# A mixture-of-experts layer on one core: all down products from split halves, with the down product two steps later

## The edit

All three down products of an expert are made from split halves. The down product of step `n` moves from step `n + 1` to step `n + 2`, the gate halves are made two steps ahead, and the held halves grow from four to five, the ring shrinks from 12 slots to 10, and units are loaded in a new order. The overflow down product puts each block of output columns on a band of 32 partitions, with 16 matmuls of 128 columns in place of four of 512, summed in PSUM; ScalarE weighs it in one instruction and VectorE's four-step sum is gone. Its rows are scattered as quarters of a row, and the lists hold quarter indices for them. The scatter comes one expert earlier.

```diff
-MORE = 4
-SPLIT = (2,)
-HELD = 4
+MORE = 2
+HELD = 5
 ...
-            if kind == GATE:
-                return 3 * n - 1 if n else 0
-            if kind == UPPER:
-                return 3 * n if n else 1
-            return min(3 * n + 4, 3 * NP - 1)
+            if kind == DOWN:
+                return min(3 * n + 6, 2 * NP + n)
+            return max(3 * n - 2, 2 * n) + kind
 ...
-            for n in range(NP + 1):
+            for n in range(NP + 2):
                 SPLITS += [(GATE, n), (UPPER, n)] if n < NP else []
-                SPLITS += [(DOWN, n - 1)] if n >= 1 and (n - 1) % NB in SPLIT else []
+                SPLITS += [(DOWN, n - 2)] if n >= 2 else []
 ...
 ScalarE, step n:
-                    if n + 1 < NP:
-                        high(GATE, n + 1)
+                    if n + 1 < NP:
+                        high(UPPER, n + 1)
                     silu(n)
                     if b == 1 and e + 1 < NE:
                         tokens_high(e + 1)
+                        tokens_over(e + 1)
+                    if n >= 1:
+                        high(DOWN, n - 1)
+                    silu_over(n)
+                    if n + 2 < NP:
+                        high(GATE, n + 2)
                     if n >= 1:
                         copy_turned(n - 1)
-                    if b == 1 and e + 1 < NE:
-                        tokens_over(e + 1)
-                    if n + 1 < NP:
-                        high(UPPER, n + 1)
-                    if b in SPLIT:
-                        high(DOWN, n)
-                    silu_over(n)
 ...
 VectorE, step n:
                     if n + 1 < NP:
-                        low(GATE, n + 1)
-                    if b == 1 and e >= 1:
-                        weigh_over(e - 1)
+                        low(UPPER, n + 1)
                     if b == 1 and e + 1 < NE:
                         tokens_low(e + 1)
-                    if n >= 1 and (n - 1) % NB in SPLIT:
+                    if n >= 1:
+                        low(DOWN, n - 1)
+                    product(n)
+                    product_over(n)
+                    if n + 2 < NP:
+                        low(GATE, n + 2)
+                    if n >= 1:
                         turned_low(n - 1)
-                    product(n)
-                    if n + 1 < NP:
-                        low(UPPER, n + 1)
-                    if b in SPLIT:
-                        low(DOWN, n)
-                    product_over(n)
 ...
 TensorE, over_down:
-                        pe.matmul(overdown_ps[32 * j:32 * j + 32, :], GTo[:, n % 2, j, :], unit(i)[:, j * D:(j + 1) * D],
-                                  start=(b == 0), stop=(b == NB - 1), skip_group_check=True)
+                        for c in range(4):
+                            pe.matmul(overdown_ps[32 * c:32 * c + 32, :], GTo[:, n % 2, j, :],
+                                      unit(i)[:, j * D + c * P:j * D + (c + 1) * P], start=(b == 0 and j == 0),
+                                      stop=(b == NB - 1 and j == G - 1), skip_group_check=True)
 TensorE, down: the plain branch goes
-                    else:
-                        for j in range(G):
-                            last = pe.matmul(down_ps, GT[n % 2][:, j, :], unit(i)[:, j * D:(j + 1) * D],
-                                             start=(b == 0 and j == 0), stop=False)
 TensorE, step n:
-                        if n >= 1:
-                            turn(n - 1)
                         uppers_of(n)
                         if n >= 1:
-                            with pe.If((now if b >= 1 else before) < 1):
-                                over_down(n - 1)
-                            down(n - 1)
+                            turn(n - 1)
+                        if n >= 2:
+                            with pe.If((now if b >= 2 else before) < 1):
+                                over_down(n - 2)
+                            down(n - 2)
```

More of the change, by code:

```diff
@@ L666, in program @@
         view4 = xn_dram.rearrange("t (k d) -> (t k) d", k=G)
+        out4 = out.rearrange("t (k d) -> (t k) d", k=G)
         def gather(pool, e):
@@ L992, in read_lists @@
                     lister.then(dve.tensor_tensor(kp, over(slot[:, :]), kp, ALU.subtract))
+                    lister.then(dve.tensor_scalar(kp[:, 1, :], kp[:, 1, :], float(G), quarter[:, 0:1], ALU.mult, ALU.add))
                     dve.tensor_copy(lists[:, 1, es, :].rearrange("p e w -> p w e"), kp).then_inc(list_ready, 1)
@@ L1029, in _ @@
                     if n == FIRST + 3:
+                        lister.then(dve.scalar_tensor_tensor(slot[:, 1:2], quarter[:, 0:1], -32.0, slot[:, 1:2], ALU.mult, ALU.add))
                         read_lists(0, 4)
@@ L1193, in program @@
             WL = sb("e_WL", [P, HELD, UNIT], F32R)
-            GTh = sb("e_GTh", [P, G, P], F32R)
-            GTl = sb("e_GTl", [P, G, P], F32R)
+            GTh = sb("e_GTh", [P, 2, G, P], F32R)
+            GTl = sb("e_GTl", [P, 2, G, P], F32R)
             XEh = sb("e_XEh", [P, 2, G, P], F32R)
@@ L1201, in program @@
             GTo = sb("e_GTo", [P, 2, G, CAP2])
-            YR = sb("e_YR", [CAP2, 2, D])
             tick = sb("e_tick", [P, 1])
@@ L1206, in program @@
             GF = [X[:, 2 + i, :] for i in range(2)]
-            GT = [X[:, 4 + i, :].rearrange("p (j n) -> p j n", j=G) for i in range(2)]
             Y = X[:, 6, :]
-            Y2 = X[0:CAP2, 7, :]
+            Y2 = X[:, 7, 0:P]
             def unit(i):
@@ L1218, in program @@
             gate_ps, up_ps, turn_ps, down_ps = ps[:, 0, :], ps[:, 1, :], ps[:, 2, :], ps[:, 3, :]
-            over_ps, overdown_ps, token_ps = ps[:, 4, :], ps[:, 5, :], ps[:, 6, :]
+            over_ps, overdown_ps, token_ps = ps[:, 4, :], ps[:, 5, 0:P], ps[:, 6, :]
             overturn_ps, overtoken_ps = ps[:, 7, 0:P], ps[:, 7, 2 * P:3 * P]
@@ L1239, in program @@
             y_ready = sem("e_y_ready")
-            rest_s = sem("e_rest")
             y2_ready = sem("e_y2_ready")
@@ L1245, in program @@
             SPLITS = []
-            for n in range(NP + 1):
+            for n in range(NP + 2):
                 SPLITS += [(GATE, n), (UPPER, n)] if n < NP else []
-                SPLITS += [(DOWN, n - 1)] if n >= 1 and (n - 1) % NB in SPLIT else []
+                SPLITS += [(DOWN, n - 2)] if n >= 2 else []
             NTH = {u: i for i, u in enumerate(SPLITS)}
             consumed = {GATE: g_done, UPPER: u_done, DOWN: d_done}
-            def halves(n):
-                return len([m for m in range(n) if m % NB in SPLIT])
             block = st.enter_context(nc.Block())
@@ L1295, in copy_turned @@
                     act.wait_ge(t_done, n + 1)
-                    if n >= 1:
-                        act.wait_ge(d_done, n)
-                    act.activation(GTh[:, :, :] if n % NB in SPLIT else GT[n % 2], turn_ps.rearrange("p (j n) -> p j n", j=G),
-                                   ACT.Copy).then_inc(gt_done, 1)
+                    if n >= 2:
+                        act.wait_ge(d_done, n - 1)
+                    act.activation(GTh[:, n % 2, :, :], turn_ps.rearrange("p (j n) -> p j n", j=G), ACT.Copy).then_inc(gt_done, 1)
                     act.activation(GTo[:, n % 2, :, :], overturn_ps.rearrange("p (j n) -> p j n", j=G), ACT.Copy).then_inc(gto_done, 1)
@@ L1321, in weigh @@
                     act.activation(Y, down_ps, ACT.Copy, scale=gates[:, e, 0:1]).then_inc(y_ready, 1)
+                    act.activation(Y2, overdown_ps, ACT.Copy, scale=gates[:, e, 1:2]).then_inc(y2_ready, 1)
                 high(GATE, 0)
@@ L1326, in _ @@
                 tokens_over(0)
+                high(GATE, 1)
                 for n in range(NP):
                     e, b = n // NB, n % NB
-                    if b == 1 and e >= 1:
+                    if b == 2 and e >= 1:
                         weigh(e - 1)
                     if n + 1 < NP:
-                        high(GATE, n + 1)
+                        high(UPPER, n + 1)
                     silu(n)
@@ L1335, in _ @@
                         tokens_high(e + 1)
+                        tokens_over(e + 1)
[4 more added lines that the diff above has]
+                        high(GATE, n + 2)
                     if n >= 1:
                         copy_turned(n - 1)
-                    if b == 1 and e + 1 < NE:
-                        tokens_over(e + 1)
-                    if n + 1 < NP:
-                        high(UPPER, n + 1)
-                    if b in SPLIT:
-                        high(DOWN, n)
-                    silu_over(n)
+                high(DOWN, NP - 1)
                 copy_turned(NP - 1)
@@ L1381, in turned_low @@
                     dve.wait_ge(gt_done, n + 1)
-                    dve.tensor_tensor(GTl[:, :, :], turn_ps.rearrange("p (j n) -> p j n", j=G), GTh[:, :, :],
+                    dve.tensor_tensor(GTl[:, n % 2, :, :], turn_ps.rearrange("p (j n) -> p j n", j=G), GTh[:, n % 2, :, :],
```

(64 more changed lines are left out.)

## The program it belongs to

```python
logits = x @ wg.T                                   # 1024 tokens, 64 experts
w_topk, idx_topk = top_k(softmax(logits), 8)        # weights divided by their sum
# each expert takes at most CAPACITY = 160 tokens, in order
h = einsum('ech,efh->ecf', buf, expert_w1)          # 512 -> 2 * 1536
x1, x2 = split(h, 2)
out = einsum('ecf,ehf->ech', x1 * silu(x2), expert_w2)
combined = zeros.at[token].add(out * weight)        # and a shared expert of the same form
x = x + shared_out + combined
```

## Where the time went without the edit

| | |
|---|---|
| time, median of 3 (range) | 2653.78 us (2652.28 to 2655.78) |
| the profiled execution: its time, its span | 2651.14 us, 2649.4 us |
| granted TensorE clock, mean | 0.988 |
| PE busy | 2554.5 us, 96% |
| DVE busy | 1810.7 us, 68% |
| ACT busy | 1414.4 us, 53% |
| DMA | 714.29 MB, 270 GB/s over the span |
| L1560, plain down products | 768 + 256 records (two to a matmul), mean 597 ns |
| L1392, sums of the overflow down product | x192, mean 683 ns |

### Its profile

The page is one execution under the profiler, slowest core; times in us unless marked ns, Lnnn a source line. Parts: engine busy times, 40 slices in busy tenths (PEclk is TensorE's granted clock), DMA queues, the critical chain, the costliest instruction groups (busy, mean ns, idle before and its releaser), DMA issues.

```text
span 2649.4 us, 48853 instructions
## 1 busy us (share of the span) xinstructions
PE 2554.5 (96%) x19730; PEld 1828.1 (69%) x19730; DVE 1810.7 (68%) x1939; ACT 1414.4 (53%) x1915; POOL 553.4 (21%) x541
## 2 busy tenths in 40 slices
PE   6878989998999999999999999999999999999997
PEld 5764557776677777777767777777667777766774
DVE  7862567655787688776766877877666666655674
ACT  5641343325566566666655656656555545554563
POOL 4410010001222232232222222222222222211211
PEclk9989999998999999999999999999999999999999
DMA  7760032237899899998878989988778878877882
GB/s 201 224 195 0 2 135 99 98 149 269 318 357 365 318 346 364 368 338 329 322 290 305 364 314 356 359 328 334 281 289 308 302 287 308 305 266 258 313 339 79
DMA packets 122338, 714.29 MB, mean 270 GB/s; under 512 B 15488, under 2 KB 15616, under 8 KB 46272
## 3 DMA queue, kind: packets, MB, share of 16 engines
q1 hardware_dynamic: 102048, 665.96, 65.8%
q0 software_dynamic: 20000, 44.06, 7.9%
HBM read 684.46 MB, written 25.49 MB: 268 GB/s over the span
## 4 chain that ended last, share of the span: by engine, by line
PE 77%; DVE 0%; issue 0%; POOL 0%; ACT 0%; POOLq 0%
PE ps L1560 17%; PE ps L1478 13%; PE ps L1476 13%; PE ps L1477 13%; PE ps L1507 5%; PE ps L1526 4%; PE ps L1538 3%; PE ps L1555 2%; PE ps L1557 2%; PE ps L1556 2%; PE ps L1464 1%; PE ps L1517 0%; PE ps L1467 0%; DVE e_WL L1354 0%; DVE e_YR L1392 0%
## 5 line engine op out<-in xcount | busy, mean ns | idle before, releaser
L1354 DVE TENSOR_TENSOR e_WL<-ring,e_WH 128x2048 fp32r<-128x2048 f32 x288 | 654.1, 2285 | 84.3 <-ACT e_WH L1276 84.3
L1476 PE MATMUL ps<-e_WH,e_XEh 128*128 128x512 f32 x1536 | 670.2, 436 | 3.6 <-DVE e_XEl L1376 3.6
L1478 PE MATMUL ps<-e_WH,e_XEl 128*128 128x512 f32 x1536 | 603.6, 393 | 0.0
L1477 PE MATMUL ps<-e_WL,e_XEh 128*128 128x512 f32 x1536 | 599.7, 390 | 0.0
L1276 ACT ACTIVATE e_WH<-ring 128x2048 fp32r<-128x2048 f32 x288 | 547.0, 1919 | 17.1 <-PEq L675 17.0
L1354 DVE TENSOR_TENSOR e_WL<-e_more,e_WH 128x2048 fp32r<-128x2048 f32 x160 | 364.4, 2286 | 83.2 <-ACT e_WH L1276 83.2
L1426 POOL TENSOR_TENSOR e_tick<-e_tick 128x1 f32<-128x1 f32 x126 | 107.4, 852 | 1487.4 <-PE ps L1467 1347.5
L1284 ACT ACTIVATE X<-ps 128x512 f32<-128x512 f32 x192 | 114.7, 598 | 502.0 <-PE ps L1478 502.0
L1362 DVE TENSOR_TENSOR X<-X,ps 128x512 f32<-128x512 f32 x192 | 131.4, 684 | 353.2 <-issue 290.9
L1560 PE MATMUL ps<-ring,X 128*128 128x512 f32 x768 | 348.6, 597 | 0.0
L1476 PEld LDWEIGHTS ps<-e_WH,e_XEh 128*128 128x128 f32 x1536 | 289.6, 189 | 83.9 <-issue 30.6
(11 more groups left out here) (212 smaller groups left out, 3469.6 us busy)
## 6 DMA issues: line engine op xcount, KB each, us to landing
ring<-in_experts SPq DMA_DIRECT2D x384, 1024.0 KB, 8.1
e_more<-in_experts SPq DMA_DIRECT2D x192, 1024.0 KB, 7.2
ring<-in_shared SPq DMA_DIRECT2D x12, 1536.0 KB, 6.6
a_K<-in_ctx_k SPq DMA_DIRECT2D x32, 514.0 KB, 5.0
a_V<-in_ctx_v SPq DMA_DIRECT2D x32, 384.0 KB
a_V<-in_ctx_v SPq DMA_DIRECT2D x32, 130.0 KB
X<-in_x SPq DMA_DIRECT2D x4, 512.0 KB, 5.2
xn_scratch<-ring SPq DMA_DIRECT2D x1, 2048.0 KB, 8.2
```

The lines of the kernel that those rows point to most:

```text
L1354: dve.tensor_tensor(WL[:, at, :], unit(place(kind, n)), WH[:, at, :], ALU.subtract).then_inc(lo_done, 1)
L1476: pe.matmul(dst, h, wh, start=(k == 0), stop=False)
L1477: pe.matmul(dst, h, wl, start=False, stop=False)
L1478: last = pe.matmul(dst, l, wh, start=False, stop=(k == G - 1))
```

## On the chip

New time over old: 0.9666, so faster.

The changed kernel took 2564.78 us (median of four runs, 2561.19 to 2568.04) against 2653.03 us of the kernel before beside it. The ratio is 0.9666, 95% interval 0.9649 to 0.9682: 88 us less. Its profiled execution has a span of 2561.4 us at a mean granted clock of 0.987.

A forecast was written before the change was run, and what follows sets the result against it. TensorE was taken to pace the expert stage, with the DMA engines capping experts without overflow. Some 22 experts at 0.6 us and 42 at 1.4 us save 73 us: 2654 - 73 + 5 = 2586 us, 8 in 10 between 2562 and 2622.

The forecast's parts named there:

- The main cause: TensorE, expert stage: split down product takes 2.72 us in place of 3.43, saving 0.71 us 128 times, 91 us.
- the DMA limit: Experts without overflow: DMA engines already 98% busy at about 361 GB/s, so these shorten by 0.6 us, not 1.4.
- the ends: Two down products behind the last turn and the earlier start of a third unit cost about 5 us.
- The overflow down product: On TensorE it stays near 1 us, as 32 narrow records at 31 ns equal the eight wide ones.
- The strongest way to the other side: VectorE's 98% full queue waits for ScalarE; 40 experts grow to 28.6 us; about 2665 us; slower given 0.06.
- The time between making and use: Expert stage: two thirds of an expert or more lie between the making of a half and its use.
- VectorE's load: 26.2 us per expert, 98% full without overflow: nine halves of 2.285 us plus 5.6 us; ScalarE about 24.4 us.

## Afterwards

### Why the prediction held in direction and fell short in size

**The main cause, which held.** The gain comes from the shorter down product on TensorE, which sets the pace of the expert stage: a plain float32 down product takes it 3.43 us and one from split halves 2.72 to 2.83 us. The prediction priced this at 0.71 us for each of 128 products, 91 us. Measured: the kernel went from 2653.0 to 2564.8 us, and with nothing put back but the plain products in two of three steps it took 2653.9 us. That is 89.1 us or 0.70 us each, and it is the whole of the gain. The measured time lies at the fast end of the range given, 2562 to 2622 us, because of the 23 us that the prediction took off these 91 only 3 were lost. By the Trainium skill, FP8 and Floating Point Precision, section TensorE Precision Notes, true FP32 is four passes through the array; the trace agrees nearly, with 0.86 us for a plain matmul, 3.8 times the 0.227 us of an fp32r one, of which the split form takes three.

**The step that failed: the DMA limit.** The prediction took a DMA share of 0.98 at 361 GB/s for full, let experts without overflow shorten by 0.6 us only, and subtracted 18 us for it. These experts went from 28.08 to 26.72 us, by 1.36 us, while the DMA engines moved up to 384 GB/s at a share of 1.02. With two of three matmuls of each down product and most of their low halves left out they moved 405 GB/s and an expert took 25.3 us. Expert time fell by a factor of 1.05 and the rate rose by as much, from 357 to 365 GB/s to 377 to 384: the data went at the pace that TensorE set, and the share of 0.98 did not say how much more could be had. The Trainium skill, DMA: Bandwidth & Descriptors, section Bandwidth, has 425 GB/s measured by one core alone for 16 MB and 341 for a single 1 MB transfer; this stream of 1 MB units, several in flight, ran at 384 and 405, between the two.

**The second miss: the ends.** The prediction added 5 us for a longer tail and start. Measured by the start of each expert's token transposes, the first expert became 2.0 us longer (17.5 to 19.5), and the stretch behind the last transposes 5.3 us shorter (72.2 to 66.9). With the plain products put back this stretch took 69.1 us, so they account for 2.3 us of it. With VectorE's overflow sum put back it took 74.4 us, 7.5 more than without. With all products split and the sum gone, but without the delay, the first expert took 17.5 us and the end 66.2: the delay and its order of loads cost 2.1 us at the start and 0.7 at the end.

**The overflow down product** was taken as unchanged at about 1 us. It was 1.00 us as 8 wide records and 1.01 us as 32 narrow ones, each from its first start to that of the product behind it.

**The strongest way to the other side,** a full VectorE queue that makes experts without overflow longer, did not happen, but the runs show it to be near. Its price of 2665 us does not follow from its own terms: 40 experts longer by 0.5 us and 5 us of ends on 2654 us give 2679, and 2645 if the other 24 save 1.4 us each. What kept it away are the other two parts of the change, the delay and the removed overflow sum. The kernel before with all three products split and nothing else took 2766.7 us; with the overflow sum moved from VectorE into the array as well, 2612.8 us; the changed kernel, delay included, with that sum back in VectorE, 2613.4 us; with the delay and without the sum, 2564.8 us. So the split products lose 114 us when alone, and the delay and the removed sum are what lets them gain 88. Five held halves and a ring of 10 without the delays took 2613.8 us, so the number of buffers is not what the delay brings. What brings it, the later down product, the second buffer for the halves of the turned tile, the earlier gate halves or the order of loads, was not parted.

**The time between making and use.** The prediction put two thirds of an expert or more between the making of a half and its use. That is wrong: from 1000 to 1060 us of the changed kernel a rounded half lies ready for 8.4 to 10.2 us before the first matmul with it and a low half for 6.1 to 7.6 us, about a third and a quarter of an expert of 26.7 us. It was enough. In the kernel with all products split and no overflow sum, but without the delay, the low halves had 2.9 us at the least in that stretch.

**VectorE's load** was put at 26.2 us per expert and 98% of its time. The windows show 56 of 60 us, 93%, which is 24.9 us of an expert of 26.7; ScalarE's 24.4 us came out at 51 of 60, or 22.8 us. The prediction added durations, and durations of instructions that follow each other overlap: in the kernel with split products but no delay two low halves of 2.29 us took 4.49 us. The Trainium skill, VectorE: DVE Perf Modes, section The TRN2 errata, has (N + 151)/0.96 ns for one such instruction, 2291 ns at 2048 elements; the trace has 2289. The Trainium skill, Perfetto Trace Analysis, section Optimizing Scalar/DVE Operations, says that part of the profiled time overlaps with the next instruction, and 4.49 for two agrees.

### What to carry to other kernels

A high busy share of the DMA engines in a stretch that another engine paces need not be a limit; here it was the demand of that engine. Look for an engine that waits for data before a gain is capped by it (ScalarE waited for none of its units in the expert stage before and after the change, and 95 times in the kernel with the down products cut short), and if none does, price the cap by a kernel that does less on the pacing engine. Replacing one float32 matmul by three fp32r ones shortened the product on TensorE by a fifth, but the halves must be made somewhere; here that filled VectorE to 93%, and the same replacement without making room in VectorE's queue and without a step of delay lost 4%, at a VectorE busy for 87%: when an engine makes what the pacing one needs next, read the order of its queue as well as its load. For an engine close to full, take its load from a window's busy time and not from the sum of mean durations.

### What the runs showed of the hardware

- The DMA share of this profile passes 1: 1.03 at 403 to 405 GB/s, in the kernel whose down products were cut short. At 0.98 another 12% could still be had (361 to 405 GB/s). At 405 ScalarE waited for units to arrive, 82 us in all.
- A pause of TensorE can cost more than its length. In the kernel with split products and no overflow sum but no delay a pause of 2.41 us was followed by 4 us at a mean granted clock of 0.60, and matmuls that start every 0.23 us started every 0.43 us. It does not always follow: of five such pauses in that run three had it, and two, of 2.52 and 2.05 us, had not. In the kernel before with all three products split, with 127 us of waits for one tile, the lower level followed 26 of the 41 waits, and the mean clock over the span was 0.969 in place of 0.988.
- That pause has no releaser in the trace, and its cause stays open. In each of the ten pauses of this kind over 2 us in the two kernels with split products, no overflow sum and no delay, a 16 KB packet of the queue that loads instructions starts 0.1 to 0.5 us ahead of the pause. By the Trainium skill, Runtime: NRT & Kernel Launch, section Instruction fetch mechanics, a taken branch can force a fetch before execution goes on; branches around the overflow products do stand there, but no run here shows that this is it, since the changed kernel has nearly the same branches and 215 such packets in this stage, and none of its matmuls there is preceded by more than 0.3 us of idle time behind the first expert.
